# Stage borders of a two-layer attention and expert kernel: grouped query stage, one attention stream per layer, early weight splits

## The edit

1. The query stage works in four groups of four batches: statistics, layernorm, turns and splits of group g+1 lie between the products of group g. Its weights come in four pieces, the low parts are made on VectorE and not on GpSimd, and ScalarE writes the high parts of the queries. It also loads and splits the first pass's key and value weights and the first context, into buffers that outlive it.
2. Layer 0's two passes become one stream of 32 batches. The second pass's weights are split in batch 15, the last of the first half.
3. The output stage's weights are split in the last batch of a layer; the output stage loads x in four parts, behind its first attended rows.
4. In a layer's last batch the scores of head k+1 are issued ahead of the rest of head k.
5. Layer 0's experts: VectorE splits the second weights too (before: GpSimd). Layer 1's experts: rows are gathered two experts ahead, and the next expert's rows are turned after the second of four blocks (before: after the fourth).
6. Loops of the query, output and expert stages are written out in full.

```diff
-def query_stage(nc, tag, ident, x_rows, wq_t, bq_cols, scale, queries):
+def query_stage(nc, tag, ident, x_rows, wq_t, bq_cols, scale, queries, shared, ctx_t, ctx_parts, split_here, first_pass):
...
-        xp = [st.ps(f"xp{i}", [P, DC, P]) for i in range(2)]
+        xp = [st.ps(f"xp{i}", [P, DC, P]) for i in range(4)]
...
             @block.vector
+                group_stats(0)
+                weight_low(0)
+                for b in range(CG):
+                    split_low(b)
...
+                for g in range(NG):
                     for t in range(T):
                         n = g * T + t
                         dve.wait_ge(q_val_done, n + 1)
-                        dve.wait_ge(q_stored[t % 2], (g * T + t - t % 2) * 8)
+                        dve.wait_ge(q_hi_done, n + 1)
...
-                        nc.vector.tensor_copy(q_out[:, t % 2, :, 0, :], val).then_inc(q_hi_done, 1)
-                        dve.wait_ge(q_hi_done, n + 1)
                         nc.vector.tensor_tensor(q_out[:, t % 2, :, 1, :], val, f32(q_out[:, t % 2, :, 0, :]),
                                                 ALU.subtract).then_inc(q_lo_done, 1)
+                        if n < 2:
+                            weight_low(2 + n)
+                        if t == 0 and g + 1 < NG:
+                            group_stats(g + 1)
+                        if t in AFTER and g + 1 < NG:
+                            split_low((g + 1) * CG + AFTER[t])
+                        if g in (1, NG - 1) and t < DC:
+                            first_weights((0 if g == 1 else DC) + t)
...
             @block.scalar
...
+                        if n >= 2:
                             act.wait_ge(q_lo_done, n - 1)
+                            act.wait_ge(q_stored[t % 2], n // 2 * 16)
...
+                        nc.scalar.activation(q_out[:, t % 2, :, 0, :], qp[n % 4][:, :].rearrange("p (b q) -> p b q", b=CG), ACT.Identity,
+                                             bias=bias_s[:, t:t + 1], scale=scale).then_inc(q_hi_done, 1)
...
 def attention_pass(...)
+            if k == 0 and new_weights(b):
+                split = [("weights",)]
+            if last and k >= NH - 4:
+                split = [("out_weights", k - NH + 4)]
+            if last and engine in ("pe", "dve"):
+                scores = [("scores", i) for i in ((0, 1) if k == 0 else (k + 1,)) if i < NH]
+            if last and engine == "pe" and k < first_odd:
+                return scores[:-1] + ahead + values + turn + behind + scores[-1:]
...
                 if last:
-                    return turn + scores + evacuated + ahead + behind + values
+                    return evacuated + scores + turn + ahead + behind + values + split
...
             if last:
-                return scores + turn + scaled + evacuated + ahead + behind + values
+                if k < first_odd:
+                    return scores[:-1] + evacuated + ahead + values + turn + scaled + behind + scores[-1:] + split
+                return evacuated + scores + turn + scaled + ahead + behind + values + split
...
-            for b in range(NB):
-                program(b, b % 2, b == NB - 1, b // 2)
+            for b in range(ALL):
+                program(b, b % 2, b == ALL - 1, b // 2)
...
 def output_stage(...)
-                    sp.dma_start(w_raw[:], wo_t.rearrange("(t p) n -> p t n", p=P)).then_inc(w_in, 16)
+                    load(0)
+                    load(1)
...
 def ffn_stage(...)
-                        if q == 0 and ahead(ep, last):
-                            gather(e + 1, 1 - ep)
+                        if q == 0 and e + 2 < E:
+                            gather(e + 2)
...
+                            if q == NQD // 2 and f == TURN_AT and ahead(ep, last):
+                                turn(e + 1)
...
-                        if q == NQD // 2 and ahead(ep, last):
-                            turn(e + 1, 1 - ep, i + 1 + ep)
...
 def ffn_stage_turned(...)
-                def w1_low(n, par, c):
+                def w_low(n, par, c):
                     dve.wait_ge(w1_hi_d, n * FQ + c + 1)
                     nc.vector.tensor_tensor(w1_lo[:, par, c], w1_raw[:, par, c], f32(w1_hi[:, par, c]),
                                             ALU.subtract).then_inc(w1_lo_d, 1)
+                    dve.wait_ge(w2_hi_d, n * FQ + c + 1)
+                    nc.vector.tensor_tensor(w2_lo[:, par, c], w2_raw[:, par, c], f32(w2_hi[:, par, c]),
+                                            ALU.subtract).then_inc(w2_lo_d, 1)
```

More of the change, by code:

```diff
@@ L224, in _ @@
[L224 to L231, removed]
+                    at = (slice(None), b // CG % 2, slice(None), slice(b % CG * NQ, (b % CG + 1) * NQ))
@@ L232, in _ @@
+                group_stats(0)
+                weight_low(0)
+                for b in range(CG):
+                    split_low(b)
                 dve.wait_ge(b_in, 16)
                 nc.vector.tensor_scalar(bias_s[:], bias[:], scale, None, ALU.mult).then_inc(bias_done, 1)
-                with dve.Fori(0, NG) as g:
+                weight_low(1)
+                for g in range(NG):
                     for t in range(T):
@@ L251, in _, with weight_high, root, split_high @@
-                for b in range(NB):
+                def weight_high(p):
+                    act.wait_ge(w_in[p], 16)
+                    nc.scalar.activation(w_hi[:, :, piece(p)], w_raw[:, :, piece(p)], ACT.Copy).then_inc(w_hi_done, 1)
+                def root(g):
+                    act.wait_ge(var_ready, g + 1)
+                    of = slice(g * CG, (g + 1) * CG)
+                    nc.scalar.activation(std[:, of], veps[:, of], ACT.Sqrt).then_inc(std_ready, 1)
+                def split_high(b):
@@ L255, in _ @@
+                root(0)
+                weight_high(0)
+                for b in range(CG):
+                    split_high(b)
+                weight_high(1)
                 act.wait_ge(bias_done, 1)
-                with act.Fori(0, NG) as g:
+                for g in range(NG):
                     for t in range(T):
@@ L269, in _, with turn @@
             def _(pe):
[L270 removed]
+                def turn(b):
                     pe.wait_ge(xn_ready, b + 1)
[L272 to L273 removed]
+                    if b >= 4:
+                        pe.wait_ge(xt_lo_done, b - 3)
                     for c in range(DC):
[L275 removed]
+                        last = nc.tensor.transpose(xp[b % 4][:, c, 0:NQ], x_of[b // CG][:, b % CG, c * P:(c + 1) * P],
@@ L276, in _ @@
                                                    ident[0:NQ, 0:NQ])
                     last.then_inc(xt_done, 1)
[L278 to L281, removed]
+                for b in range(CG):
+                    turn(b)
+                for g in range(NG):
+                    pe.wait_ge(xt_lo_done, CG * (g + 1))
                     for t in range(T):
[L283 to L287, removed]
+                        n = g * T + t
+                        if n >= 4:
+                            pe.wait_ge(q_hi_done, n - 3)
+                        if g == 0:
+                            pe.wait_ge(w_lo_done, t // TP + 1)
+                        product(nc, qp[n % 4][:], [
@@ L288, in _ @@
                             ((w_hi[:, c, t * P:(t + 1) * P], w_lo[:, c, t * P:(t + 1) * P]),
-                             (xt_hi[:, c, cols], xt_lo[:, c, cols])) for c in range(DC)]).then_inc(q_done, 1)
+                             (xt_hi[:, g % 2, c], xt_lo[:, g % 2, c])) for c in range(DC)]).then_inc(q_done, 1)
+                        if t in AFTER and g + 1 < NG:
+                            turn((g + 1) * CG + AFTER[t])
 def assign_banks(plan, banks):
@@ L417, in group, with parts_here, wo_piece, new_weights @@
             return b * NG + g
+        def parts_here(b):
+            return 32 * len(range(FIRST_KEPT + (b - FIRST_KEPT) % 2, b + 1, 2))
+        def wo_piece(n):
+            half, at = divmod(n * PIECE, DC * TW)
+            cols = slice(n * PIECE, (n + 1) * PIECE)
+            return (w_raw, c_flat)[half][:, at:at + PIECE], wo_hi[:, cols], wo_lo[:, cols]
+        def new_weights(b):
+            return (b + 1) % NB == 0 and b + 1 < ALL
         def cut(parts):
@@ L895, in _, with load @@
-                    with sp.Fori(0, NB // 2) as i:
-                        for par in range(2):
-                            b = i * 2 + par
-                            sp.wait_ge(o_lo_done, i * 2)
-                            sp.dma_start(o_raw[:, par], attended[:, bass.ds(b, 1)].rearrange("p o t q -> p (o t) q")
-                                         ).then_inc(o_in[par], 16)
+                    def load(b):
+                        if b >= 2:
+                            sp.wait_ge(o_lo_done, b - 1)
+                        sp.dma_start(o_raw[:, b % 2], attended[:, b]).then_inc(o_in[b % 2], 16)
@@ new lines, in _ @@
+                    load(0)
+                    load(1)
```

(82 more changed lines are left out.)

377 lines of the change are left out of this document (224 added, 153 removed).

## What the kernel has to compute

```python
x = x + L0_xattn(layernorm(x), ctx)   # 16 heads of 64
x = x + L0_ffn(layernorm(x))          # 8 experts, each takes its 400 best tokens, hidden 2048, exact gelu
x = x + L1_xattn(layernorm(x), ctx)   # 16 heads of 32
x = x + L1_ffn(layernorm(x))          # 8 experts, a token goes to its best one (200 slots each), hidden 512, relu

# attention of either layer
q, k, v = (layernorm(x) @ Wq + bq), (ctx @ Wk + bk), (ctx @ Wv + bv)
out = softmax(q @ k.T * hd ** -0.5) @ v @ Wo + bo
```

## Where the time went without the edit

| what | us |
|---|---|
| median of 3 runs | 4282.99 |
| the profiled execution, own time | 4288.38 |
| its span in the trace | 4286.6 |
| TensorE busy in it | 3723.5 (87%) |
| VectorE busy | 2509.1 (59%) |
| ScalarE busy | 1996.8 (47%) |
| GpSimd busy | 418.8 (10%) |

### Profiler output for the unedited kernel

The page is one execution under the profiler, slowest core; times in us unless marked ns, Lnnn a source line. Parts: engine busy times, 40 slices in busy tenths (PEclk is TensorE's granted clock), DMA queues, the critical chain, the costliest instruction groups (busy, mean ns, idle before and its releaser), DMA issues. The chain is left out here.

```text
span 4286.6 us, 60489 instructions
## 1 busy us (share of the span) xinstructions
PE 3723.5 (87%) x22074; PEld 3420.5 (80%) x22074; DVE 2509.1 (59%) x4887; ACT 1996.8 (47%) x3942; POOL 418.8 (10%) x341
## 2 busy tenths in 40 slices
PE   5799999987999999764699899569999999997557
PEld 4799999986999999643699899559999999996345
DVE  4477767763666666536433333246777777775555
ACT  2355555543555555311344444225666656653133
POOL 0000000000000000020234333200000000000225
PEclk9899999987999999786799999879999999996768
DMA  3644444424334333132344433343233233220344
GB/s 112 206 132 140 159 148 137 136 68 139 108 107 131 113 109 109 49 95 73 116 129 122 125 114 114 76 147 95 66 98 95 66 98 95 66 70 19 105 148 120
DMA packets 272635, 466.90 MB, mean 109 GB/s; under 512 B 49220, under 2 KB 181444, under 8 KB 260076
## 3 DMA queue, kind: packets, MB, share of 16 engines
q1 hardware_dynamic: 259308, 443.43, 33.5%
q0 software_dynamic: 13056, 19.86, 2.3%
HBM read 290.35 MB, written 101.76 MB: 91 GB/s over the span
## 5 line engine op out<-in xcount | busy, mean ns | idle before, releaser
L734 ACT ACTIVATE a_work<-a_sc,a_neg_max 100x722 f32<-100x722 f32 x497 | 429.1, 863 | 659.5 <-DVE a_neg_max L814 659.5
L68 PE MATMUL a_up<-a_wv_hi,a_c_lo 128*121 128x512 f32 x1152 | 475.8, 413 | 78.1 <-DVE a_wv_lo L774 78.1
L68 PE MATMUL a_up<-a_c_hi,a_wk_lo 128*128 128x362 f32 (+1 forms) x1536 | 523.1, 341 | 0.0
L68 PE MATMUL a_up<-a_c_lo,a_wk_hi 128*128 128x362 f32 (+1 forms) x1536 | 504.3, 328 | 0.0
L68 PE MATMUL a_up<-a_c_hi,a_wk_hi 128*128 128x362 f32 (+1 forms) x1536 | 503.4, 328 | 0.0
L814 DVE TENSOR_REDUCE a_neg_max<-a_sc 100x1 f32<-100x722 f32 x497 | 449.4, 904 | 47.8 <-PE a_sc L659 47.3
L68 PE MATMUL a_up<-a_wv_lo,a_c_hi 128*121 128x512 f32 x1152 | 456.3, 396 | 0.0
L68 PE MATMUL a_up<-a_wv_hi,a_c_hi 128*121 128x512 f32 x1152 | 455.7, 396 | 0.0
L821 DVE TENSOR_TENSOR a_pt<-a_tp,a_pt 121x600 fp32r<-121x600 f32 x512 | 397.9, 777 | 91.0 <-ACT a_pt L740 82.2
L718 ACT ACTIVATE a_kx<-a_up,a_bk 128x362 fp32r<-128x362 f32 (+1 forms) x768 | 387.4, 561 | 127.4 <-PE a_up L68 127.1
L667 PE MATMUL a_tp<-ident,a_work 100*121 100x100 f32 x3072 | 420.1, 274 | 15.4 <-DVE a_work L806 15.4
(11 more groups left out here) (279 smaller groups left out, 7522.0 us busy)
## 6 DMA issues: line engine op xcount, KB each, us to landing
f_w_raw<-in_L_w SPq DMA_DIRECT2D x80, 1024.0 KB
a_c_hi<-ctx_parts SPq DMA_DIRECT2D x32, 1452.0 KB, 6.9
a_c_lo<-ctx_parts SPq DMA_DIRECT2D x32, 1452.0 KB, 11.4
a_q_in<-queries SPq DMA_DIRECT2D x512, 50.0 KB, 2.2
a_c_raw<-in_ctx_t SPq DMA_DIRECT2D x16, 1452.0 KB, 6.6
ctx_parts<-a_c_hi SPq DMA_DIRECT2D x16, 1452.0 KB, 4.9
ctx_parts<-a_c_lo SPq DMA_DIRECT2D x16, 1452.0 KB, 8.8
a_kx<-a_k_low SPq DMA_DIRECT2D x256, 90.5 KB, 2.2
```

The source lines that it names most:

```text
L68: last = nc.tensor.matmul(out, w, m, start=(first and n == 0), stop=(final and n == len(todo) - 1))
L734: nc.scalar.activation(probs[:, k % 2, 0:NK].rearrange("p (a n) -> p a n", a=2), scores_at(k, last)[0:NQ, :, 0:KH], ACT.Exp, bias=neg_max[ ...
```

## Timing with the edit

Change in run time: -4.4%.

The changed kernel takes 4098.41 us (median of 4 runs, 4087.65 to 4100.11) against 4283.07 (4279.65 to 4287.44): a ratio of 0.9563, 95% interval 0.9544 to 0.9582. It is 185 us faster. Layer 0's last batch, in the six traces whose code for it is the changed kernel's, took 50.7 to 55.2 us, layer 1's 75.6 to 79.8, layer 0's query stage from its first turn 111.0 to 113.6 in six traces that share it. The changed kernel's own trace has 52.2, 75.6 and 111.0.

The account below looks back on a forecast made before the run. TensorE was taken to bound little where the change acts, standing at the joints of the stages. Gains of 30 + 18 + 50 + 30 + 26 + 45 + 10 + 18 + 15 = 242 us gave 4041 us, range 3990 to 4095.

Parts of the forecast that it names:

- the middle of layer 0: Between layer 0's passes: half-clock last batch and reload cost about 56 us extra, weight splits give back 6; gain 50 us.
- the gaps ahead of the output stages: TensorE stands from 1811 to 1853 us in layer 0; a 10 us restart stays: gain 30, layer 1's like gap 26.
- the gap ahead of the first attention pass: From about 140 to 163 us, a load and a split; split early, some 18 us go.
- layer 0's query stage: First projection, waiting until 63.95 us, should begin near 21 with groups of four batches; gain about 30 us.
- layer 1's query stage and its gaps: The stage and the gap behind it give about 45 us, less than the lead because VectorE becomes its bound.
- the scores one head ahead: In the layers' last batches (46 and 85 us, TensorE 6.44 of 10 busy at half clock): gains 10 and 18 us.
- the experts: VectorE's splits no longer beside GpSimd's in layer 0, earlier turns in layer 1: 15 us gained.
- The strongest way to slower: Layer 0's experts: VectorE's added splits and longer unrolled streams make TensorE wait a third of 800 us: 4300 us, called unlikely.

## Looking back

### Why the prediction was wrong

The forecast was 4041 us, within 3990 to 4095: 242 us to be gained at the borders of the stages. 185 were gained, and the time lies 3 us above the range. The direction and the mechanism were right; several terms were mis-sized, wrong or left out.

**The main cause of the gain** is that TensorE no longer stands at borders while weights and rows are loaded and split. Three kinds of border carry it in the traces: the middle of layer 0, where two passes became one stream (54.0 us), the gaps ahead of the output stages (33.9 and 31.5), and the gap ahead of the first attention pass (19.1). The forecast had 50, 30, 26 and 18 for them. Separating the two passes again, with nothing else changed, took 4153.07 us against 4098.41, which shows the largest of these terms by itself. The gaps ahead of the output stages and of the first pass are read from the two traces and were not put back one at a time. The largest gain outside the borders, 43.7 us in layer 0's experts, has a cause of its own: 34.1 of it came from taking the split of the second expert weights off GpSimd.

**Missed: the start of an attention stream.** The forecast counted the gap ahead of it and nothing behind. From its first matmul to the end of its first batch it became 9.9 us slower in layer 0 and 13.9 in layer 1. Before, TensorE waited 25 and 27 us just ahead of that place for the value weights' low parts, and SyncE's 16 (in layer 1, 32) query loads, whose issuing takes 10.1 and 15.3 us in the changed kernel, had most of their issue time in that shadow. With the weights ready they stood in front of the small moves that free the low-key buffer. Issuing the moves first gave 9.4 us back in layer 1. In layer 0 it gave nothing (89.3 us became 91.1): the move then met full DMA engines (up to 416 GB/s of contexts and parts). With the writing out of the second context put off as well, the start took 83.1 us.

**Mis-sized: layer 0's query stage,** forecast 30 us, measured 13.1. The forecast had the right start (near 21, measured 19.36 us) and named the store of a query tile as a bound, but allowed too little for it. A tile's two buffers and a store of 2.7 us held ScalarE up for 28.3 us, and as ScalarE also makes the next group's high parts, TensorE stood 25.1 us at the group borders. With four buffers the kernel took 4078.03 us, 20.4 less, and the stage alone lost 20.5, so with the 13.1 the forecast's 30 would have been reached.

**Mis-sized: layer 1's query stage and its gaps,** forecast 45, measured 26.9. VectorE as its bound was named, but not where: the statistics and layernorm of the next group, 6.3 us in one piece, lie between the first tile's low part and the first turn of that group, and with only four tiles a group TensorE has nothing to do meanwhile (three waits, 20.7 us). The stage itself grew from 61.8 to 78.4 us, which took back 16.6 of the 43.5 us that its two gaps gave. Done a group earlier, in a kernel that also issued the key moves first and wrote the second context out later, the stage took 69.5 in place of 78.4 us, and that kernel 4071.88.

**Wrong: the scores one head ahead,** forecast 10 and 18 us, measured -3.2 and 8.1. Without them the last batches took 48.9 and 83.8 us; with them layer 0's took 50.7 to 55.2 over six traces (52.2 in the changed kernel's own) and layer 1's 75.6 to 79.8 (75.6). Low busy time of TensorE was taken for room. What held layer 0's last batch was VectorE taking the values' output away, 13.4 us in 7 waits with the scores ahead and 13.1 without. The scores ahead added something at the batch's start: TensorE waited 4.4 us for the low keys in place of 1.7, and its next matmuls ran at half clock. In layer 1 they do help, by less than half of the forecast.

**Mis-sized the other way: the experts,** forecast 15 us in both layers, measured 43.7 and 6.3. The strongest way to slower had been that VectorE, given the second weights as well, would hold TensorE up. The opposite came: with the split back on GpSimd the kernel took 4134.47 us and the stage 652.3 in place of 618.2. (That way to slower also took the stage for 800 us or so; it was 661.9, and a third more would have come to about 4260, not 4300.) The forecast named the cause, VectorE's splits beside GpSimd's, and sized it too small. With GpSimd's subtractions a VectorE subtraction stood, at six of the changes of expert, for 4.5 to 5.2 us beside four GpSimd ones in a row, and TensorE waited 4.1 to 4.9 us behind each, 25.6 us in all, with a lower clock after it. The other pieces of that subtraction were not slower: the median is 575 or 576 ns with GpSimd's splits and without.

**Layer 1's output stage and routing** had no term and took 9.3 us more. 5.9 of them are TensorE's waits for the attended rows' low parts behind the stage's first product, 3.3 us before and 9.2 in the changed kernel; the rest was not traced.

The misses add up: -17, -24, -18, -23 and +35 us, with +14 from the border terms and -8 from the output stages and routing, come to -41, the distance from 242 to the 200.7 of the traces. The other three executions were 10 to 12.5 us longer than the profiled one, and why is not shown, as there is no trace of them. The trace of the kernel with the split back on GpSimd points at it: stages whose code is the changed kernel's took 15.8 us more there, among them layer 0's query stage 2.6, the two last batches 2.7 and 2.6, and layer 1's output stage and routing 4.0; the granted clock in layer 0's last batch was 0.60 there and 0.67 in the profiled execution.

### What to carry to other kernels

When a wait is removed, list what else was done in its shadow: small moves, buffer stores and issue time of a DMA queue step out as the next waits, and each can be read before the change from what the other engines do while the critical one stands. A gap is worth its length only when the stage behind it starts as fast as before. In a pipelined stage, look for the lump: a batch of work on a helper engine costs by where it stands in that engine's order, not by its share of busy time. And before a mean is called a slowdown of every piece, look at the median and the longest: a few long pieces at the wrong place can be the whole cost.

### What the runs showed of the hardware

- GpSimd stopped VectorE: with GpSimd subtracting too, six of the VectorE subtractions on 128 x 400 took 4.46 to 5.18 us, each beside four GpSimd subtractions in a row of 1.3 us; the median stayed at 576 ns (mean 766 and 575).
- A small DMA (90.5 KB, 2.2 us to landing at the median) held its waiter 12.9 us when it was issued behind several megabytes on full DMA engines. The page DMA: Bandwidth & Descriptors of the Trainium skill, section Queues, rings and completion order, says that each DMA engine takes the descriptors of one issuer's ring in order; this agrees.
- Issuing counts: 32 loads of 50 KB kept SyncE 15.3 us, 0.48 us each; 16 of them at the start of layer 0's stream took 10.1 us.
- Behind the 6.2 us hole at the end of layer 0's query stage TensorE's granted clock was 0.54 in the stretch from 130 to 135 us (near 1.2 GHz), where it was working again, and 0.78 in the next one; so such a hole costs more than its length.
- The same code in the stretches at half clock varies with the granted clock: layer 0's last batch took 50.7 us at a mean of 0.70 and 55.2 at 0.58.
